# A feature-interaction kernel: third tile gathered by units, Grams and other work in turn, pair products packed in three chunks, later chunk copies on ScalarE

### What does this kernel compute?

```python
e = jnp.stack([tbl_f[ids[:, f]] for f in range(26)], axis=1)        # [512, 26, 128]
combined = jnp.concatenate([e, r_dense_x[:, None, :]], axis=1)      # [512, 27, 128]
z = jnp.einsum('bfd,bgd->bfg', combined, combined)[:, TRIU_I, TRIU_J]   # [512, 351]
h = jnp.concatenate([z, r_dense_x], axis=1)                         # [512, 479]
h = jnp.maximum(h @ W_top1 + b_top1, 0.0)                           # 479 -> 512
h = jnp.maximum(h @ W_top2 + b_top2, 0.0)                           # 512 -> 256
y = h @ W_top3                                                      # 256 -> 1
```

### What was edited?

Tile 2 is gathered, transposed and turned by units, as tile 3 was. From chunk 10 on ScalarE makes all chunk copies. Places 27 to 31 of a sample in `xt`, zeros before, hold a second copy of five hot vectors, written by ScalarE; a matching places all 351 pairs into three chunks of 128 rows, so the first layer's pair products go from four chunks to three. The fold goes from one masked copy to three smaller ones, the last waiting for the first, and all pair products now wait for it. The pair products of tiles 0 to 2 are cut in a part a (blocks 0 and 2) and a part b (blocks 1 and 3). `ORDER` is rewritten; Gram 0 stands ahead of turn 7. The copies of `ps_g` to `z` read every fourth column. Three memsets (of `xt`, twice, and of `z`) go.

```diff
-WHOLE_TILES = TILES - 1
+WHOLE_TILES = TILES // 2
...
-FOLDS = PER // 2
-FOLDED = PER - FOLDS
+PACKED = ((0, 5, 6), (1, 2), (3, 4))
+FOLDED = len(PACKED)
 GROUP = QUADS
-GRAM_ROWS = (GROUP - 1) * ROWS + VECTORS
+TWICE = (FIRST_HOT + 1, FIRST_HOT + 2, FIRST_HOT + 3, FIRST_HOT + 5, FIRST_HOT + 6)
+TWICE_PIECES = ((0, 3), (3, 5))
...
+ACT_FROM = 2 * CHUNKS
...
-ORDER = (*(("turn", k) for k in range(EARLY, 7)),
-         ("turn", 7), ("gram", 0), ("dense", 0), ("gram", 1), ("gram", 2), ("turn", 8), ("turn", 9), ("gram", 3),
-         ("gram", 4), ("pairs", 0), ("turn", 10), ("gram", 5), ("layer 2", 0), ("turn", 11), ("gram", 6), ("layer 3", 0),
-         ("turn", 12), ("gram", 7), ("dense", 1), ("turn", 13), ("pairs", 1), ("turn", 14), ("layer 2", 1),
-         ("gram", 8), ("layer 3", 1), ("turn", 15), ("gram", 9), ("gram", 10), ("turn", 16), ("gram", 11), ("dense", 2),
-         ("turn", 17), ("gram", 12), ("pairs", 2), ("turn", 18), ("gram", 13), ("layer 2", 2), ("turn", 19), ("gram", 14),
-         ("layer 3", 2), ("gram", 15), ("dense", 3), ("pairs", 3), ("layer 2", 3), ("layer 3", 3))
+L1_DVE, L1_ACT = (0, 2), (1, 3)
+
+ORDER = (("gram", 0), ("turn", 7), ("gram", 1), ("turn", 8), ("gram", 2), ("turn", 9), ("gram", 3),
+         ("gram", 4), ("dense", 0), ("pairs a", 0), ("turn", 10), ("gram", 5), ("pairs b", 0), ("turn", 11), ("gram", 6),
+         ("layer 2", 0), ("turn", 12), ("gram", 7), ("layer 3", 0), ("gram", 8), ("dense", 1), ("pairs a", 1), ("turn", 13),
+         ("gram", 9), ("pairs b", 1), ("turn", 14), ("gram", 10), ("layer 2", 1), ("turn", 15), ("turn", 16), ("gram", 11),
+         ("layer 3", 1), ("turn", 17), ("gram", 12), ("dense", 2), ("pairs a", 2), ("pairs b", 2), ("turn", 18),
+         ("gram", 13), ("layer 2", 2), ("turn", 19), ("gram", 14), ("layer 3", 2), ("gram", 15), ("dense", 3),
+         ("pairs", 3), ("layer 2", 3), ("layer 3", 3))
...
+def vector_at(position):
+
+    return position if position < VECTORS else TWICE[position - VECTORS]
+
+
+def places_of_pairs():
+
+
+
+    options = {}
+    for row in range(ROWS):
+        for column in range(COLS):
+            i, j = vector_at(row), vector_at(column)
+            if i != j:
+                c, r = divmod(column, QUADS)
+                chunk = [f for f in range(FOLDED) if c in PACKED[f]][0]
+                options.setdefault((min(i, j), max(i, j)), []).append((row, r, chunk, c))
...
+    for pair in sorted(options):
+        assert place(pair, set())
+    return taken
...
+        def by_act(k):
+
+            return k % 2 == 1 or k >= ACT_FROM
...
-                width = VECTORS if q == QUADS - 1 else ROWS
                 for r in range(QUADS):
-                    src = ps_g[ROWS * q:ROWS * q + width, n % 2, :, 0:GPB * GROUP * COLS].rearrange(
-                        "p k (g m) -> p k g m", g=GPB)[:, :, :, q * COLS + r * PER:q * COLS + (r + 1) * PER]
+                    src = ps_g[ROWS * q:ROWS * (q + 1), n % 2, :, 0:GPB * GROUP * COLS].rearrange(
+                        "p k (g m) -> p k g m", g=GPB)[:, :, :, q * COLS + r:(q + 1) * COLS:QUADS]
                     first = q * GROUPS + u * GPU
-                    dst = z[ROWS * r:ROWS * r + width, t % 2, :, first:first + GPU].rearrange("p c (k g) -> p k g c", k=UNIT_BANKS)
+                    dst = z[ROWS * r:ROWS * (r + 1), t % 2, :, first:first + GPU].rearrange("p c (k g) -> p k g c", k=UNIT_BANKS)
...
-            pool.memset(xt[:, 0:BATCH // 2, VECTORS:ROWS], 0.0).then_inc(pads_zeroed, 1)
...
+            for t in range(WHOLE_TILES, TILES):
...
+                for u in range(UNITS):
+                    for k in range(PER_UNIT - 1 if (t, u) == (TILES - 1, UNITS - 1) else PER_UNIT):
+                        at = u * PER_UNIT + k
+                        pool.indirect_dma_start(
+                            out=rows[:, t, FIRST_STREAMED + at, :], out_offset=None, in_=streamed_table,
+                            in_offset=bass.IndirectOffsetOnAxis(ap=row_numbers[:, t, at:at + 1], axis=0),
+                        ).then_inc(unit_landed[t][u], 16)
...
+                if t < WHOLE_TILES:
+                    s = chunk_slots(c)
+                    pe.wait_ge(rows_landed[t][c], 16 * len([f for f in s if f != DENSE]))
+                elif c == 0:
+                    s = range(FIRST_STREAMED)
+                    pe.wait_ge(wide_landed[t], 16 * WIDE)
+                else:
+                    u = c - 1
                     s = range(FIRST_STREAMED + u * PER_UNIT, FIRST_STREAMED + (u + 1) * PER_UNIT)
...
+                    if (t, u) == (TILES - 1, UNITS - 1):
+                        pe.wait_ge(unit_landed[t][u], 16 * (PER_UNIT - 1))
                         pe.wait_ge(singly_landed, 16 * P)
                     else:
-                        pe.wait_ge(unit_landed[u], 16 * PER_UNIT)
+                        pe.wait_ge(unit_landed[t][u], 16 * PER_UNIT)
+                if DENSE in s:
+                    pe.wait_ge(dense_landed, 16)
                 if k >= 2:
-                    pe.wait_ge(xt_act if k % 2 else xt_dve, k // 2)
+                    if by_act(k - 2):
+                        pe.wait_ge(xt_act, act_to(k - 2))
+                    else:
+                        pe.wait_ge(xt_dve, dve_to(k - 2))
...
-                    pe.wait_ge(pads_zeroed, 1 + t // (TILES // 2))
+                    pe.wait_ge(second_copies, 1 + t // (TILES // 2))
...
-                if t == WHOLE_TILES:
-                    pe.wait_ge(xt_dve, chunks_to(LAST_CHUNK + 1 + u, 0))
-                    pe.wait_ge(xt_act, chunks_to(LAST_CHUNK + 1 + u, 1))
-                elif u == 0:
-                    pe.wait_ge(xt_dve, chunks_to((t + 1) * CHUNKS - 1, 0))
-                    pe.wait_ge(xt_act, chunks_to((t + 1) * CHUNKS - 1, 1))
+                if t >= WHOLE_TILES or u == 0:
+                    needed = t * CHUNKS + (1 + u if t >= WHOLE_TILES else CHUNKS - 1)
+                    pe.wait_ge(xt_dve, dve_to(needed))
+                    pe.wait_ge(xt_act, act_to(needed))
...
-                    last = pe.matmul(ps_g[0:GRAM_ROWS, n % 2, g // GPB, at:at + GROUP * COLS],
-                                     vectors[:, b * ROWS:b * ROWS + GRAM_ROWS], xt[:, b:b + GROUP, 0:COLS], start=True, stop=True)
+                    last = pe.matmul(ps_g[:, n % 2, g // GPB, at:at + GROUP * COLS],
+                                     vectors[:, b * ROWS:b * ROWS + P], xt[:, b:b + GROUP, 0:COLS], start=True, stop=True)
...
-            def layer_1_pairs(t):
+            def layer_1_pairs(t, blocks):
 
                 def pairs(n, c):
 
-                    return pe.matmul(l1_block(t, n), w1p_sb[:, c, n * P:(n + 1) * P], z[:, t % 2, c, :],
-                                     start=False, stop=(c == FOLDS - 1), skip_group_check=True)
+                    return pe.matmul(l1_block(t, n), w1p_sb[:, c, n * P:(n + 1) * P], z[:, t % 2, PACKED[c][0], :],
+                                     start=False, stop=(c == FOLDED - 1), skip_group_check=True)
 
                 if t == 0:
                     pe.wait_ge(w1p_landed, 16)
-                pe.wait_ge(z_dve, (t + 1) * UNITS)
-                pe.wait_ge(z_act, (t + 1) * UNITS)
-                for n in l1_order(t):
-                    for c in range(FOLDS, FOLDED):
-                        pairs(n, c)
                 pe.wait_ge(folded, (t + 1) * UNITS)
-                for n in l1_order(t):
-                    for c in range(FOLDS):
+                for n in blocks:
+                    for c in range(FOLDED):
...
-                    layer_1_pairs(i)
+                    layer_1_pairs(i, range(N1))
+                elif step == "pairs a":
+                    layer_1_pairs(i, L1_DVE)
+                elif step == "pairs b":
+                    layer_1_pairs(i, L1_ACT)
...
-                mask = second_sb[:, :, None, None].broadcast_to([P, FOLDS, QUADS, GPU])
-                dve.copy_predicated(samples[:, 0:FOLDS], mask, samples[:, FOLDED:PER]).then_inc(folded, 1)
+
+                def take(chunks, masks, others):
+                    mask = second_sb[:, masks, None, None].broadcast_to([P, masks.stop - masks.start, QUADS, GPU])
+                    return dve.copy_predicated(samples[:, chunks], mask, samples[:, others])
+
+                take(slice(0, 1), slice(0, 1), slice(5, 6)).then_inc(half_folded, 1)
+                take(slice(1, 4, 2), slice(2, 4), slice(2, 5, 2))
+                dve.wait_ge(half_folded, n + 1)
+                take(slice(0, 1), slice(1, 2), slice(6, 7)).then_inc(folded, 1)
...
-            dve.memset(z[:, :, :, (QUADS - 1) * GROUPS:P], 0.0).then_inc(z_zeroed, 1)
...
-                if (step, i) == ("gram", UNITS + 1):
-                    dve.memset(xt[:, BATCH // 2:BATCH, VECTORS:ROWS], 0.0).then_inc(pads_zeroed, 1)
...
+            def copy_twice(half):
+
+                act.wait_ge(hot_xt_dve, (TWICE[-2] - FIRST_HOT + 1) // 2)
+                act.wait_ge(hot_xt_act, HOT // 2)
```

(136 more changed lines are left out.)

### What does the profiler show before the change?

How to read it: one execution, slowest core, us unless ns; L and a number is a source line. 1 busy time by engine, 2 the same in 40 slices (tenths; PEclk the granted TensorE clock), 3 DMA queues, 4 the chain that set the end, 5 groups by cost and what they waited for, 6 DMA issues and landing times.

```text
span 117.5 us, 2521 instructions
## 1 busy us (share of the span) xinstructions
PE 107.1 (91%) x738; PEld 93.5 (80%) x738; DVE 85.8 (73%) x201; ACT 82.0 (70%) x200; POOL 73.1 (62%) x78
## 2 busy tenths in 40 slices
PE   5999999999999986599599999699999999996892
PEld 5867787787786864599589998599898999985890
DVE  6599979998998974078997589922498984859211
ACT  5299999999999980178973497803599862889031
POOL 6778777777777777777777767777767730000000
PEclk9999999999999999999999999999999999999999
DMA  2994573827455278941211211211211220000000
GB/s 52 280 211 100 159 203 85 224 62 207 98 186 194 79 228 270 311 121 46 66 47 51 68 46 46 71 46 51 68 46 51 64 53 0 0 0 0 6 0 1
DMA packets 6132, 11.45 MB, mean 97 GB/s; under 512 B 2308, under 2 KB 3589, under 8 KB 5990
## 3 DMA queue, kind: packets, MB, share of 16 engines
q1 hardware_dynamic: 3830, 6.61, 19.6%
q0 software_dynamic: 2272, 4.66, 14.1%
q10 hardware_dynamic: 16, 0.02, 0.0%
HBM read 11.27 MB, written 0.00 MB: 96 GB/s over the span
## 4 chain that ended last, share of the span: by engine, by line
PE 32%; POOL 27%; DVE 16%; issue 10%; ACT 6%; DMA 6%; POOLq 0%; DVEq 0%
POOL rows L346 21%; DVE z L258 14%; PE ps_m L475 12%; PE ps_g L455 10%; PE ps_m L500 6%; DMA rows<-streamed_table_dram,row_numbers 6%; ACT z L258 5%; POOL rows L351 4%; PE ps_t L432 2%; PE ps_t L475 2%; DVE z L556 1%; DVE xt L241 1%; POOL xt L338 1%; ACT xt L241 0%; DVE y L561 0%
## 5 line engine op out<-in xcount | busy, mean ns | idle before, releaser
L346 POOL DMA_INDIRECT rows<-streamed_table_dram,row_numbers x48 | 48.3, 1006 | 14.6 <-issue 14.6
L258 DVE COPY z<-ps_g 32x56 f32<-32x56 f32 x128 | 32.8, 256 | 11.1 <-PE ps_g L455 9.3
L258 ACT COPY z<-ps_g 32x56 f32<-32x56 f32 (+1 forms) x128 | 33.1, 258 | 10.0 <-PE ps_g L455 8.6
L455 PE MATMUL ps_g<-xt 128*123 128x112 f32 x256 | 30.0, 272 | 1.5 <-DVE xt L241 1.2
L455 PEld LDWEIGHTS ps_g<-xt 128*123 128x123 f32 x256 | 28.7, 187 | 2.2 <-DVE xt L241 1.4
L581 DVE TENSOR_TENSOR onehot<-ps_g,codes_sb 125x1024 fp32r<-125x1024 f32 (+1 forms) x16 | 23.0, 1479 | 1.3 <-PE ps_g L380 1.3
L398 PE MATMUL ps_m<-onehot,hi 125*128 125x512 f32 x64 | 18.6, 418 | 0.6 <-DVE onehot L581 0.4
L364 POOL DMA_INDIRECT rows<-streamed_table_dram,row_numbers x15 | 14.2, 947 | 4.6 <-issue 4.6
L655 ACT ACTIVATE distance<-ps_g,codes_sb 125x512 f32<-125x512 f32 x24 | 14.9, 702 | 2.6 <-PE ps_g L380 2.2
L398 PE MATMUL ps_m<-onehot,lo 125*128 125x512 f32 x64 | 15.9, 391 | 0.0
L475 PE MATMUL ps_m<-z,w1p_sb 128*128 128x128 f32 x112 | 13.7, 278 | 2.2 <-DVE z L258 2.0
(11 more groups left out here) (42 smaller groups left out, 87.1 us busy)
## 6 DMA issues: line engine op xcount, KB each, us to landing
table<-tbl_dram SPq DMA_DIRECT2D x8, 448.0 KB
rows<-streamed_table_dram SPq DMA_DIRECT2D x128, 0.5 KB
w1p_sb<-w_pairs_dram SPq DMA_DIRECT2D x1, 1024.0 KB, 8.1
rows<-streamed_table_dram,row_numbers POOLq DMA_INDIRECT x63, 2.5
w_sb<-w_dram SPq DMA_DIRECT2D x1, 512.0 KB, 6.9
table<-tbl_dram SPq DMA_DIRECT2D x8, 52.0 KB
rows<-r_dense_x_dram SPq DMA_DIRECT2D x1, 256.0 KB, 5.5
w1d_sb<-w_dense_dram SPq DMA_DIRECT2D x1, 256.0 KB, 2.9
```

Of the source, the lines that this page charges most:

```text
L258: last = copy(dst, src)
L346: pool.indirect_dma_start(out=rows[:, t, f, :], out_offset=None, in_=streamed_table, in_offset=bass.IndirectOffsetOnAxis(ap=row_numbers[:, ...
L455: last = pe.matmul(ps_g[0:GRAM_ROWS, n % 2, g // GPB, at:at + GROUP * COLS], vectors[:, b * ROWS:b * ROWS + GRAM_ROWS], xt[:, b:b + GROUP, ...
```

### How fast was the old version?

| | |
|---|---|
| time, median of 3 runs | 118.54 us (118.45 to 118.66) |
| profiled execution: its time / its span | 119.3 us / 117.5 us |
| PE busy | 107.1 us (91%) |
| PEld (weight loads) busy | 93.5 us (80%) |
| VectorE (DVE) busy | 85.8 us (73%) |
| ScalarE (ACT) busy | 82.0 us (70%) |
| GpSimd (POOL) busy | 73.1 us (62%) |
| TensorE clock granted | 1.000 of full speed |

### What was predicted before the run?

From 46 us to the last Gram PE was taken as the limit, except VectorE in the first tile. Gains of 1.05 + 2.0 + 0.25 = 3.3, rounded to 3.4, gave 118.54 - 3.4 = 115.1 us, range 113.5 to 117.0.

### What happened to the run time?

The kernel now needs 1.5% less time.

| | before | after |
|---|---|---|
| median | 118.50 us (4 runs) | 116.26 us (4 runs, 116.14 to 116.77) |
| ratio, 95% interval | | 0.9847 [0.9803, 0.9891] |
| both measured again | 117.99 us (17 runs) | 116.43 us (6 runs); 0.9894 [0.9827, 0.9961] |
| profiled execution: time / span | 119.3 / 117.5 us | 116.26 / 114.4 us |
| PE / DVE / ACT busy | 107.1 / 85.8 / 82.0 us | 104.3 / 83.5 / 87.4 us |

By the medians of the first set the kernel is 2.2 us faster; the ratio of that set makes it 1.8 us, that of the second set 1.3 us. A span "at full clock" is that of an execution with a mean granted clock of 0.998 or more.

What follows compares the result with a forecast made beforehand.

Steps and rivals of the forecast that it cites:

- The holes of TensorE: PE's idle stretches before the change: about 1.6 us filled at chunk 7, 1.6 us closed by the alternation.
- The hole ahead of chunk 7: PE's 2.17 us wait for gathered rows ahead of Gram 0; Gram 0 put first fills about 1.6 us.
- VectorE's chain of `z` copies and folds: First tile: VectorE is the limit, fold 3 ends near 60.6 and the first pairs start there, against 60.91 before.
- The hot phase "untouched": The phase ahead of the stretch from 46 us to the last Gram; claimed untouched, last hot column copied 45.63 to 46.64.
- The rest of tile 0's term: Tile 0: of 1.6 us from the hole and 0.95 from shorter pairs, 1.05 us is kept.
- ScalarE's copies of the repeated columns fit under the last lookup: End of the hot phase: ScalarE's copies of the repeated columns fit under the last lookup; no size given.
- The pairs of tiles 1 and 2, less new waits for `y` and folds: Tiles 1 and 2: 1.9 us from pairs, plus 1.6 of old holes closed, less 1.5 of new waits: 2.0 us.
- The tail: Last pairs: all wait 0.7 us for the three-step fold, and last 0.95 less; gain 0.25 us.
- The fold of three instructions: VectorE's fold: one instruction of 263 ns becomes three on smaller pieces, an estimated 0.65 us.
- Gathers 1.3 us earlier without GpSimd's memset: GpSimd's removed memset lets gathers start 1.3 us earlier, so rows still land ahead of their transposes.
- The way to slower: Strided `z` copies from PSUM take 340 ns instead of 256, VectorE limits everywhere: about 119.5 us; slower overall 0.06.

### Why the direction was right and the size too large

The forecast was 115.1 us, 3.4 us less than before, in a range of 113.5 to 117.0. Measured were 116.26 us, 2.2 us less; measured again, the ratio of 0.9894 makes 1.3 us, and the spans at full clock are 1.8 us shorter. The time lies in the range, and the forecast gain was half as large again as the largest of these. Some of its terms missed one way and some the other (0.4 us more gained up to the first pairs, 0.6 less behind them), so that the sum came as near as it did is in part luck.

The main cause of the gain is one that the forecast had only half: the shorter pair products and the new order work only together. With the packing alone (three chunks of pair products, old order) the kernel took 118.22 us (ratio 1.0034 to the kernel before), with the new order, the units and the ScalarE chunk copies alone 117.68 us (0.9975), with both 116.43 us (0.9894). By the medians of the spans at full clock the first is worth 0.1 us, the second 0.2 and both 1.8. The packing takes 0.95 us of TensorE work from each tile, but makes all pair products wait for VectorE's folds; in the old order TensorE then stood 3.2 us ahead of them in three tiles instead of 1.4. In the new order a Gram of tile 2 stands between the last Gram of tile 1 and tile 1's pairs, for which tile 2 has to be gathered by units; tiles 0 and 2 had such a Gram before. With that one Gram moved behind the pairs of tile 1 the span at full clock rose by 1.8 us, which is the whole gain. The Gram is needed for it and not enough: with the same order and no packing the gain was 0.2.

The spans of the profiles by stretch (us):

| | before | packing alone | order and units alone | both |
|---|---|---|---|---|
| start to first pairs | 60.91 | 60.90 | 60.41 | 60.18 |
| first pairs to Gram 15 | 43.70 | 43.10 | 42.83 | 41.54 |
| Gram 15 to the end | 12.89 | 12.70 | 12.86 | 12.68 |
| span | 117.5 | 116.7 | 116.1 | 114.4 |
| median span at full clock | 116.0 (116.2 beside the last column) | 115.9 | 115.8 | 114.4 |

The middle stretch has most of it: 0.60 and 0.87 alone, 2.16 together. These columns are one execution each, and the last row shows that the first three were long ones and the fourth was not, so the differences to before are too large by up to 1.5 us. Surer is the step from the third column, 0.3 us above its median, to the fourth: 1.29 us of the middle stretch, nearly all of the 1.4 us that the packing gives on top of the new order by the medians.

Point by point:

- **The holes of TensorE, summed from one execution of before: this step failed in size, and it is most of the miss.** Between the profiled executions the gain was 3.1 us, near the forecast 3.4: 0.73 up to the first pairs for some 0.3 forecast, 2.16 for 2.75 in the middle and 0.21 for 0.25 in the tail. But that of before was 0.8 us longer than the median from which the 3.4 were taken. In which hole the 0.8 us lay isn't known.
- **The hole ahead of chunk 7 (2.17 us, about 1.6 us to be filled by Gram 0): filled, but worth little.** With turn 7 put back ahead of Gram 0 the changed kernel took 116.93 us, its wait was 0.78 us and its span 114.7 instead of 114.4. In the first tile VectorE's chain of `z` copies and folds sets when the pairs begin, as the forecast had said of itself: the last fold ends at 60.03 and the pairs start at 60.18. What TensorE wins ahead of it turns into a wait of 1.20 us ahead of Gram 4. All of the change moved the first pairs by 0.73 us, from 60.91 to 60.18, where the forecast had them at 60.6.
- **The hot phase "untouched": not so, and again worth little.** The last hot column was copied at 45.19 us instead of 45.63, as VectorE's cast at the start was 1.13 us shorter without GpSimd's memset beside it. With the two early memsets put back Gram 0 started 0.38 us later, the first pairs only 0.11, and the kernel took 116.36 us.
- **The rest of tile 0's term (1.05 us in all, so some 0.75 from its 0.95 of shorter pairs): the packing brought nothing there.** From the first pairs to those of tile 1 both kernels with the new order take the same: 16.04 us unpacked, 76.45 less 60.41, and 16.05 packed, 76.23 less 60.18. What ate it was left out of the sum. The Gram's stationary operand grew from 123 to 128 columns, and its weight load from 187 to 192 ns: a Gram takes 1.77 us instead of 1.71 (starts at 78.01 and 79.78, against 78.67 and 80.38 unpacked), some 1.0 us over 16 Grams. And ScalarE's copies of the repeated columns fit under the last lookup only for the first half of the batch. Those for the second half take 1.56 us ahead of its activation of `h1`, so that TensorE waits in the middle of layer 2; from the start of these products to the next step it takes 2.42 us (67.26 to 69.68) instead of 1.80 unpacked (68.17 to 69.97).
- **The pairs of tiles 1 and 2, less new waits for `y` and folds: about right.** The waits ahead of the dense products of tiles 1 and 2 are 0.71 and 0.50 us, 1.21 against the forecast 1.5, and the hole of 1.01 ahead of tile 1's pairs is gone. From these pairs to Gram 15 the kernel takes 25.49 us and the unpacked one 26.79, 1.30 less where the forecast had 1.9 for the shorter pairs; the wider Grams take some 0.4 of the difference.
- **The tail (0.25 us to be gained, shorter products against a wait for the fold): about right.** Gram 15 to the end went from 12.89 to 12.68 us: the products are 0.9 us shorter, against a fold that all of them wait for (1.55 us of idle time instead of 0.84).
- **The fold of three instructions: shorter than forecast,** 0.43 us instead of 0.65.
- **Gathers 1.3 us earlier without GpSimd's memset: wrong.** The first one starts at 2.99 us after and at 2.98 before: with the memset gone GpSimd waits 1.51 us for the indices to land instead. The transposes were late by at most 0.58 us all the same.
- **The way to slower, `z` copies that take 340 ns as they read every fourth column: not so,** 258 ns.

The ScalarE copies: its activation of `h1` with the order and units alone, then two rows of the changed kernel:

```profile
66.76 0.63 ACT L693 ACTIVATE h<-ps_m,b_sb 128x128 f32<-128x128 f32 x2
```

```profile
66.20 1.56 ACT L712 COPY xt<-xt 128x768 f32<-128x768 f32 x2
67.78 0.63 ACT L698 ACTIVATE h<-ps_m,b_sb 128x128 f32<-128x128 f32 x2
```

and what they do to TensorE in layer 2 of tile 0:

```profile
67.26 0.62 PE L511 MATMUL ps_m<-h,w_sb 128*128 128x128 f32 x4
68.20 1.64 PE L511 MATMUL ps_m<-h,w_sb 128*128 128x128 f32 x12 [0.33 <-ACT h L698]
```

The groups behind the price of the wider Grams, before and after. On the Trainium skill's page "TensorE: Matmul & The Clock Gate", section "LDWEIGHTS (loading the stationary operand)", the time of a weight load goes with its columns and not with its rows; 187 to 192 ns for 123 to 128 columns agrees in direction.

```profile
L455 PEld LDWEIGHTS ps_g<-xt 128*123 128x123 f32 x256 | 28.7, 187 | 2.2 <-DVE xt L241 1.4 <-DVE z L258 0.5 <-issue 0.2
```

```profile
L471 PEld LDWEIGHTS ps_g<-xt 128*128 128x128 f32 x256 | 29.8, 192 | 3.0 <-issue 2.8
```

What stays open: why the executions of before spread over 1.6 us of span at full clock and those of the changed kernel over 0.3; and where between 1.3 and 2.2 us the gain lies, as the intervals of the two ratios overlap. The prices of the wider Gram and of the second ScalarE copies were read from rows and not tried by themselves. Nor were the chunk copies on ScalarE, the cut of the pair products in two parts, and the pair weights, 768 KB with the packing instead of 1,024 KB, whose transfer runs beside the gathers of the first tile.

### What carries over to other kernels?

Work taken from the busiest engine is worth only what the order of steps lets through: ask of each shortened step which wait ends just ahead of it and what other work can stand there. A change that makes one step shorter and its input later (here products that all wait for a fold) needs independent work between producer and consumer, and the two parts should be measured together and apart. Compare the time of the profiled execution with the median before summing its holes: here it was 0.8 us longer, and holes of a long execution were taken from the time of an ordinary one.

### What did the runs show of the hardware?

- VectorE's cast of `select` (128 x 1000, fp32 in SBUF) took 1.75 us in the kernel before, where GpSimd ran a memset that started at 1.43 and took 1.39 us, and 0.62 us without the memset; with it put back the cast took 1.74 us again. The Trainium skill's page "SBUF — State Buffer", section "Who interferes with whom", has VectorE's copies and casts in a two-port mode and GpSimd share one port pair, of which one blocks until the other is done. The trace agrees: the cast was 1.13 us longer. The two rows of the kernel before:

```profile
1.43 1.39 POOL L338 MEMSET xt<- 128x1280 f32 x1
...
1.60 1.75 DVE L567 CAST select<-ident 128x1000 fp32r<-128x1000 f32 x1
```

- Three masked copies of 32, 64 and 32 elements took 0.43 us in all, where one of 96 elements took 0.263 us. Their means are 193 and 230 ns, so they overlap.
- In the kernel with Gram 8 moved TensorE ran four short passes (0.60 us from 72.04), stood 2.68 us, and its granted clock then fell: eight dense passes took 1.75 us instead of 1.13 and twelve pair passes 2.56 instead of 1.50; the granted clock of the stretches was:

```profile
70.00:75.00 5.00, 2.64 (x24) 2.19 (x21) 3.07 (x15) 4.13 (x16) 3.77 (x4) 1.00 0.20 55
75.00:76.00 1.00, 0.68 (x4) 0.71 (x5) 0.17 (x1) 0.00 (x0) 0.89 (x1) 0.83 0.23 67
76.00:77.00 1.00, 1.00 (x6) 1.00 (x6) 0.00 (x0) 0.00 (x0) 0.70 (x2) 0.50 0.23 62
```

(stretch, length, busy PE, PEld, DVE, ACT, POOL, granted clock, DMA share, GB/s). The level of 0.50 is 1.2 GHz of 2.4; it held to 79 us. Executions of the same kernel without the drop had spans of 116.1 to 116.3 us, so the 1.8 us that moving the Gram costs isn't the clock.
